# Cross attentions with keys as score rows, and the sums of probabilities on TensorE in the passes without projections

## The diff under test

The scores now have 128 keys as rows and the tokens of four heads as columns (512), so that the probabilities come out in the orientation that the value product reads and are not turned. One pass handles the four heads of a group; there are 8 passes in a layer, of 17 (layer 0) or 16 (layer 1) key tiles each. ScalarE copies each tile of scores to SBUF (KEEP), VectorE keeps a running elementwise maximum (MAX). At the end of a pass the maximum is turned (TURN), reduced, put on a diagonal and spread over all rows by a matmul with ones (ROW). In the next pass VectorE subtracts it (SUB), ScalarE takes the exponential (EXP) and the high half (HI), and GpSimd makes the low half (LO; VectorE in the last pass, LOV). The sums over keys are made in one of two ways. In a pass that also makes projections, GpSimd adds the tiles up (SUM), and a matmul with ones sums the rows (END). In the other passes TensorE multiplies both halves by ones into a PSUM bank of its own (PVS); two banks are left for scores. The queries are projected straight into columns (QA, QB). In layer 0 the passes with key projections are 1, 3 and 5 (3 also values); in layer 1 they are 0 to 6 (1, 3 and 5 also values, 0 the last three steps of values).

```diff
+    for g in range(GROUPS):
+        h = g + 1
+        ahead = h < GROUPS
+        new_keys = ahead and h % per_kv == 0
+        new_values = ahead and h % per_pair == 0
...
+        pe_sums = not (new_keys or new_values or first_values)
+        for i in range(tiles + DELAY):
+            k = i - DELAY
+            scored = ahead and 0 <= k < tiles
...
+            if new_keys and i % 4 == 0 and i // 4 < chunks:
+                plan += [("K", i // 4)]
...
+            if g and i == 2:
+                plan += [("WOA", g - 1, 0), ("WO", g - 1, 1)]
...
+            if values and i >= 4 and i % 2 == 0:
+                plan += [("V", values.pop(0))]
...
+            if scored:
+                plan += [("S", h, k)]
+            if 1 <= i <= tiles:
+                plan += [("HI", g, i - 1)]
+            if i < tiles:
+                plan += [("EXP", g, i)]
+            if scored:
+                plan += [("KEEP", h, k)]
+            if 1 <= i <= tiles:
+                plan += [] if pe_sums else [("SUM", g, i - 1)]
+                plan += [("LO" if ahead else "LOV", g, i - 1)]
+            if i + 1 < tiles:
+                plan += [("SUB", g, i + 1)]
+            if scored:
+                plan += [("MAX", h, k)]
+            if 2 <= i <= tiles + 1:
+                plan += [("PVS" if pe_sums else "PV", g, i - 2)]
+            if i == tiles + 1 and not pe_sums:
+                plan += [("END", g)]
+        if ahead:
+            plan += boundary(g, h, [("V", k) for k in values])   # INV, QA, TURN, QB, NEG, OUT, ROW, SUB 0, QCOL
...
# TensorE
-                    elif kind == "T":
...
-                        for n, tile in enumerate(tiles):
-                            for half in range(2):
-                                mm = pe.transpose(bank[:, (2 * n + half) * P:(2 * n + half + 1) * P],
-                                                  prob[:, 2 * (p % 2) + half, tile * P:(tile + 1) * P], ident)
...
+                        three_passes(pe, dst, [(k_hi[:, k], k_lo[:, k], q_hi[:], q_lo[:])]
+                                     ).then_inc(self.sem("s_full"), 1)
...
+                        pe.wait_ge(self.sem("p_lo"), self.before.get("p_lo", 0) + self.unit(e) + 1)
...
+                        mm = three_passes(pe, banks[:, OUT_BANK, :], [(*v, pt_hi[:, buf, :], pt_lo[:, buf, :])], **edge)
+                        if kind == "PVS":
...
+                            pe.matmul(banks[:, SUM_BANK, :], ones_r[:], pt_hi[:, buf, :], start=(tile == 0), stop=False)
+                            mm = pe.matmul(banks[:, SUM_BANK, :], ones_r[:], pt_lo[:, buf, :], start=False,
+                                           stop=(tile == self.tiles - 1))
...
# ScalarE
-                        nc.scalar.activation(prob[:, slot, o:o + w], banks[:, c, 0:w], ACT.Exp,
-                                             bias=stat[:, slot, 10:11], accum_out=stat[:, slot, c:c + 1]
-                                             ).then_inc(self.sem("exps"), 1)
...
+                        nc.scalar.activation(scores[:, u % SLOTS, :], banks[:, u % SCORE_BANKS, :],
+                                             ACT.Copy).then_inc(self.sem("s_kept"), 1)
...
+                        nc.scalar.activation(s, s, ACT.Exp).then_inc(self.sem("exps"), 1)
...
+                        nc.scalar.activation(pt_hi[:, u % 3, :], scores[:, u % SLOTS, :],
                                              ACT.Copy).then_inc(self.sem("p_hi"), 1)
...
# VectorE
-                        nc.vector.tensor_reduce(stat[:, slot, 5 + c:6 + c], banks[:, c, 0:self.cuts[c]],
-                                                AX.X, ALU.max).then_inc(self.sem("max_step"), 1)
...
+                            ins = nc.vector.tensor_tensor(top[:], top[:], s, ALU.max)
...
+                        nc.vector.tensor_tensor(s, s, banks[:, MAX_BANK, :], ALU.add).then_inc(self.sem("subs"), 1)
...
+                        nc.vector.reciprocal(inv_row[:], banks[:, SUM_BANK, :] if on_pe else self.end_bank
+                                             ).then_inc(self.sem("e_inv"), 1)
...
# GpSimd
+                    if e[0] == "LO":
...
+                        nc.gpsimd.tensor_tensor(pt_lo[:, u % 3, :], scores[:, u % SLOTS, :],
+                                                pt_hi[:, u % 3, :].bitcast(F32), ALU.subtract
+                                                ).then_inc(self.sem("p_lo"), 1)
+                    elif e[0] == "SUM":
...
+                            ins = nc.gpsimd.tensor_tensor(total[:], total[:], s, ALU.add)
```

More of the change, by code:

```diff
@@ L76, in part @@
     return bass.ds(start, size)
[L79 to L199, removed]
-        return o
[L203 to L207, removed]
@@ new lines, with attention_plan, first_scores, boundary @@
+RING = 4
+GROUPS = 8
+SLOTS = 17
+SCORE_BANKS = 2
+SUM_BANK, OUT_BANK, MAX_BANK, WORK_BANKS = 2, 3, 4, (5, 6, 7)
+DELAY = 3
+def attention_plan(layer, tiles, per_kv, per_pair):
+    chunks, value_steps = (tiles + 3) // 4, (tiles + 1) // 2
+    def first_scores(c):
+        units = [(0, k) for k in range(4 * c, min(4 * c + 4, tiles))]
+        return [e for u in units for e in (("S", *u), ("KEEP", *u), ("MAX", *u))]
+    def boundary(g, h, leftover):
+        o = [("INV", g)] if g >= 0 else []
+        if h + 1 < GROUPS:
+            o += [("QA", h + 1)]
+        o += leftover + [("TURN", h)]
+        if h + 1 < GROUPS:
+            o += [("QB", h + 1)]
+        o += [("NEG", h)]
+        if g >= 0:
+            o += [("OUT", g)]
+        o += [("ROW", h), ("SUB", h, 0)]
+        if h + 1 < GROUPS:
+            o += [("QCOL", h + 1)]
+        return o
+    plan, early_values = [], 0
+    if layer == 0:
+        plan += [("WK",), ("CTX", 0), ("WV",)]
+        for c in range(4):
+            plan += [("CTX", c)] if c else []
+            plan += [("K", c), ("V", 2 * c), ("V", 2 * c + 1)]
+            plan += [("QA", 0), ("QB", 0), ("QCOL", 0), ("QHI", 0), ("QLO", 0)] if c == 0 else []
+            plan += first_scores(c)
+        plan += [("K", 4), ("V", 8)] + first_scores(4)
+        early_values = 9
+    else:
+        plan += [("WK",), ("WV",), ("K", 0), ("K", 1), ("V", 0), ("QA", 0), ("QB", 0), ("QCOL", 0), ("QHI", 0),
+                 ("QLO", 0)]
+        for c in range(4):
+            plan += first_scores(c)
+            plan += [("K", c + 2)] if c < 2 else [("WK",)] if c == 2 else []
+            plan += [("V", c + 1)]
+        early_values = 5
+    plan += boundary(-1, 0, [])
+    for g in range(GROUPS):
[3 more added lines that the diff above has]
+        new_values = ahead and h % per_pair == 0
+        values = list(range(value_steps)) if new_values else []
+        first_values = list(range(early_values, value_steps)) if g == 0 else []
+        pe_sums = not (new_keys or new_values or first_values)
+        for i in range(tiles + DELAY):
+            k = i - DELAY
+            scored = ahead and 0 <= k < tiles
+            if i == 1 and ahead:
+                plan += [("QHI", h), ("QLO", h)]
+            if i == 1 and new_values:
+                plan += [("WV",)]
+            if new_keys and i % 4 == 0 and i // 4 < chunks:
+                plan += [("K", i // 4)]
+            if first_values and i % 2 == 0 and first_values[0] <= i // 2 + 1:
+                plan += [("V", first_values.pop(0))]
+            if g and i == 2:
+                plan += [("WOA", g - 1, 0), ("WO", g - 1, 1)]
+            if g and i == 3:
+                plan += [("WO", g - 1, 2), ("WO", g - 1, 3), ("XADD",)]
+            if values and i >= 4 and i % 2 == 0:
+                plan += [("V", values.pop(0))]
+            if i == 14 and h + 1 < GROUPS and (h + 1) % per_kv == 0:
+                plan += [("WK",)]
+            if scored:
[19 more added lines that the diff above has]
+            plan += boundary(g, h, [("V", k) for k in values])
+        else:
+            plan += [("INV", g), ("OUT", g)] + [("WOA", g, 0)] + [("WO", g, j) for j in (1, 2, 3)] + [("XADD",)]
+    return plan
@@ L214 @@
     "WV": {"wv_hi": 2, "wv_lo": 2},
[L215 to L219, removed]
-    "S": {"s_full": 1},
-    "MAX": {"max_step": 1},
-    "NEG": {"neg_max": 1},
+    "QA": {"work": 1, "q_part": 1},
+    "QB": {"q_part": 1},
+    "QCOL": {"q_col": 1},
+    "QHI": {"q_hi": 1},
+    "QLO": {"q_lo": 1},
+    "K": {"work": 1, "k_full": 1, "k_hi": 1, "k_lo": 1},
+    "V": {"work": 1, "v_full": 1, "v_hi": 1, "v_lo": 1},
+    "S": {"s_full": 1},
+    "KEEP": {"s_kept": 1},
+    "MAX": {"s_max": 1},
+    "TURN": {"work": 1, "m_turned": 1},
+    "NEG": {"m_neg": 1, "m_diag": 1},
+    "ROW": {"m_row": 1},
+    "SUB": {"subs": 1},
     "EXP": {"exps": 1},
-    "T": {"t_full": 1, "p_hi": 1, "p_lo": 1},
+    "HI": {"p_hi": 1},
+    "LO": {"p_lo": 1},
+    "LOV": {"p_lo": 1},
+    "SUM": {"sums": 1},
     "PV": {"pv": 1},
[L226 to L229, removed]
-}
-ITEMS = {"WK": 1, "WV": 2, "QMM": 4, "WO": 8}
-T_READ = {"QMM": "q_row", "QTR": "q_col", "V": "v_lo", "T": "p_lo", "NORM": "r_row", "WO": "x_sum"}
```

(182 more changed lines are left out.)

326 lines of the change are left out of this document (123 added, 203 removed).

## The computation

```python
q = query @ Wq                      # 128 tokens x 32 heads x 128; layer 1: + bq
k, v = kv @ Wk, kv @ Wv             # layer 0: 2176 keys (context and the tokens), layer 1: 2048; layer 1: + bkv
scores = einsum(q, k) * 128 ** -0.5 # grouped heads: 8 key heads, 4 query heads to each in layer 1
attn = softmax(scores, axis=-1)     # over the keys
x = x + einsum(attn, v) @ Wo        # layer 1: + bo
```

## The kernel as it stood

| | before |
|---|---|
| median of the runs | 1344.51 us |
| the profiled execution | 1342.59 us, span 1340.8 us |
| TensorE busy | 1258.1 us (94%), 7600 matmul records |
| VectorE busy | 733.5 us (55%) |
| ScalarE busy | 667.9 us (50%) |
| GpSimd busy | 130.1 us (10%) |
| chain of waits, share by engine | PE 83%, DVE 7%, ACT 5%, issue 3% |
| granted TensorE clock, mean | 0.982 of full speed |

### Profiler output for the unedited kernel

How to read it: one execution, slowest core, us unless ns; L and a number is a source line. 1 busy time by engine, 2 the same in 40 slices (tenths; PEclk the granted TensorE clock), 3 DMA queues, 4 the chain that set the end, 5 groups by cost and what they waited for, 6 DMA issues and landing times.

```text
span 1340.8 us, 20172 instructions
## 1 busy us (share of the span) xinstructions
PE 1258.1 (94%) x7600; PEld 1042.7 (78%) x7600; DVE 733.5 (55%) x1568; ACT 667.9 (50%) x1617; POOL 130.1 (10%) x114
## 2 busy tenths in 40 slices
PE   6999999999999897899999999999999877999996
PEld 4988888978978665588889788888978677778772
DVE  5465565446556254235644464456445467778782
ACT  4355454346546244225544453345345447778771
POOL 0000000000002000000000000000000004565560
PEclk9999999999999999999999999999999979999997
DMA  7011111031031546021010310111025266888820
GB/s 238 1 33 40 55 41 56 1 95 40 1 95 62 182 134 215 14 63 40 9 48 1 103 55 1 60 43 56 1 64 191 101 202 242 300 297 294 304 77 9
DMA packets 73772, 129.41 MB, mean 97 GB/s; under 512 B 6712, under 2 KB 19771, under 8 KB 73420
## 3 DMA queue, kind: packets, MB, share of 16 engines
q1 hardware_dynamic: 73676, 128.11, 28.9%
HBM read 127.77 MB, written 0.33 MB: 96 GB/s over the span
## 4 chain that ended last, share of the span: by engine, by line
PE 83%; DVE 7%; ACT 5%; issue 3%; DMA 1%; SPq 0%; POOL 0%; POOLq 0%; DVEq 0%; ACTq 0%
PE banks L479 15%; PE banks L480 14%; PE banks L481 14%; PE banks L690 8%; PE banks L1462 4%; PE banks L637 4%; PE banks L722 4%; PE banks L1522 3%; ACT prob L786 2%; PE banks L985 2%; PE banks L1502 2%; PE banks L1487 1%; PE banks L1488 1%; PE banks L715 1%; PE banks L1492 1%
## 5 line engine op out<-in xcount | busy, mean ns | idle before, releaser
L807 DVE TENSOR_TENSOR pt_lo<-banks,pt_hi 128x512 fp32r<-128x512 f32 (+1 forms) x272 | 182.4, 671 | 159.9 <-ACT pt_hi L794 159.8
L794 ACT ACTIVATE pt_hi<-banks 128x512 fp32r<-128x512 f32 (+1 forms) x272 | 159.6, 587 | 159.7 <-PE banks L690 158.0
L786 ACT ACTIVATE prob<-banks,stat 128x448 f32<-128x448 f32 (+1 forms) x288 | 185.4, 653 | 13.0 <-DVE stat L874 13.0
L868 DVE TENSOR_REDUCE stat<-banks 128x1 f32<-128x448 f32 (+1 forms) x288 | 175.7, 639 | 11.9 <-PE banks L481 11.8
L690 PE MATMUL banks<-const,prob 128*128 128x128 f32 x1056 | 160.8, 274 | 20.5 <-ACT prob L786 16.9
L479 PE MATMUL banks<-pt_hi,v_hi 128*128 128x256 f32 x528 | 174.1, 330 | 2.6 <-DVE heads L902 2.6
L690 PEld LDWEIGHTS banks<-const,prob 128*128 128x128 f32 x1056 | 128.2, 141 | 51.1 <-issue 26.2
L480 PE MATMUL banks<-pt_lo,v_hi 128*128 128x256 f32 x528 | 148.8, 282 | 0.0
L481 PE MATMUL banks<-pt_hi,v_lo 128*128 128x256 f32 x528 | 148.8, 282 | 0.0
L479 PE MATMUL banks<-k_hi,q_hi 128*128 128x448 f32 (+1 forms) x288 | 116.1, 403 | 2.5 <-ACT prob L786 2.5
L479 PE MATMUL banks<-wv_hi,ctx_hi 128*128 128x256 f32 x392 | 111.1, 283 | 2.2 <-DVE wv_lo L807 1.7
(11 more groups left out here) (268 smaller groups left out, 2356.1 us busy)
## 6 DMA issues: line engine op xcount, KB each, us to landing
s_w<-s_in SPq DMA_DIRECT2D x36, 1024.0 KB, 5.5
ring<-Wq SPq DMA_DIRECT2D x64, 256.0 KB, 3.4
ring<-Wo SPq DMA_DIRECT2D x64, 256.0 KB, 3.0
s_w<-s_out SPq DMA_DIRECT2D x16, 1024.0 KB, 5.5
m_wo<-m_wo SPq DMA_DIRECT2D x32, 256.0 KB, 3.0
s_acum<-acum_rows SPq DMA_DIRECT2D x16, 512.0 KB, 6.1
e_w<-e_w SPq DMA_DIRECT2D x6, 1024.0 KB, 9.6
prob<-ctxT SPq DMA_DIRECT2D x4, 896.0 KB, 10.1
```

What stands on the lines that cost most here:

```text
L786: nc.scalar.activation(prob[:, slot, o:o + w], banks[:, c, 0:w], ACT.Exp, bias=stat[:, slot, 10:11], accum_out=stat[:, slot, c:c + 1]).the ...
L794: nc.scalar.activation(pt_hi[:, n % 3, 0:w], bank[:, 0:w], ACT.Copy).then_inc(self.sem("p_hi"), 1)
L807: return nc.vector.tensor_tensor(out, in0, hi.bitcast(F32), ALU.subtract)
L868: nc.vector.tensor_reduce(stat[:, slot, 5 + c:6 + c], banks[:, c, 0:self.cuts[c]], AX.X, ALU.max).then_inc(self.sem("max_step"), 1)
```

## Forecast, written ahead of the run

TensorE bounded the cross attentions before; afterwards GpSimd would stand in the path of every tile. TensorE's savings of 50 us against 48 us in six passes and 20 us elsewhere gave about 18 us slower: 1360 us, range 1315 to 1398.

## On the chip

The kernel now needs 11.0% more time.

The changed kernel takes 1492.94 us (median of four runs, 1490.61 to 1496.20) against 1344.91 us before (median of four): 1.1103 times the time, 95% interval 1.1080 to 1.1126, 148 us slower. The profiled execution took 1493.11 us, with a span of 1491.3 us.

The account below looks back on a forecast made before the run.

Parts of the forecast that it names:

- TensorE's savings, about 50 us: Cross attentions: 1056 transposes (95 us) and wider value products (10) saved, sums (45) and maxima/row spreading (10) added; about 50 back.
- GpSimd's two operations a tile, 2.6 us: In every tile's path, SUM and LO on GpSimd cost about 2.6 us a tile, 42 to 45 us a pass.
- the 48 us built on it: Six passes projecting keys and no whole set of values: GpSimd pace plus turn, 8 us over TensorE's need each.
- some 8 us at 0.6 to 0.7 us a step: Turn between passes: GpSimd idles through last scores, KEEP, MAX, TURN, reduction, ROW, SUB and EXP, some 8 us.
- In the other ten the turn is mostly covered: Ten passes outside the six: query and output products mostly cover the turn, leaving 2 us each.
- ScalarE stays just below: ScalarE's three operations a tile, near 1.9 us, stay just below being the bound.
- 20 us for ten turns "with the first pass's start": The ten other passes' turns at 2 us each, together with the first pass's start, cost 20 us.

## Review

### Why the prediction was wrong

The forecast was 1360 us, slower by 18, in a range of 1315 to 1398; it is slower by 148. A pass is the work on one group of four heads over all keys, a turn the change from one pass to the next. The main cause of the measured outcome is that TensorE, which before was idle for 41 of 960 us in the attentions, now waits at the end of chains over three engines: its idle time grew by 147.6 us in all while its busy time stayed. Taken away one by one, the links cost: the reciprocal in the turn between passes 48 us, the order in which ScalarE and VectorE round projections 45 us (measured with the other three away), the addition of probabilities on GpSimd 39 us, the late split of the context 11 us. With all four away the kernel takes 1344.8 us, 1.001 times the kernel before. The kernels without the reciprocal or the addition leave out the division or the sums over keys: their times price these links, and no complete kernel reached them.

- **TensorE's savings, about 50 us: right, and hidden.** With the four links away TensorE is busy 1212.5 us, 45.6 us less than before. In the change itself busy time is 1261.0 us, as before. Part of the reason is seen in the traces: a product behind a wait has a longer record (0.50 us against 0.40 us), and the mean granted clock is 0.950 where it was 0.982. By these means TensorE stood at the lower level, 1.2 GHz, for some 150 us of the span where it was 48 us, worth up to 50 us of work at 2.4 GHz (an estimate: with two levels, a mean of 0.950 over 1491.3 us leaves 149 us at the lower one, 0.982 over 1340.8 us leaves 48 us, and half of the 101 us between them is lost). The start of layer 0, below, shows how.
- **GpSimd's two operations a tile, 2.6 us: the price was right, the 48 us built on it too small.** They come every 2.5 us. The prediction gave 8 us over TensorE's need to each of six passes that project keys and no whole set of values. With the addition nearly gone 39 us came back in the median, and in the traces all of it in these six passes (367 us together with the change, 321 us without the addition). But such a pass took 58.7 us with the change, where TensorE's own work is about 42 us (an estimate by its pace in the timeline): 17 us over and not 8. With the addition nearly gone it took 51.3 us, with all four links away 47.3 us. The Trainium skill's GPSIMD Engine Reference, section Engine selection, has elementwise work on two inputs about twice as slow there as on VectorE; the traces agree, 1.30 us against 0.69 us for the subtraction of 128x512.
- **The turn, which the prediction put at "some 8 us at 0.6 to 0.7 us a step": this step failed.** The list of steps left out the reciprocal, which VectorE takes between the last maximum and the reduction of the maxima. The kernel before takes its reciprocals on 128x2 (0.17 us), the change on 128x512: 3.35 us, where a copy of the same size takes 0.69 us. It was the largest single term, 48 us, and the prediction had nothing for it. Nor were the turns outside the six passes covered: with a copy in its place a pass with keys and values fell from 81.4 to 75.7 us and one without projections from 43.8 to 41.8 us.
- **"In the other ten the turn is mostly covered", 2 us a pass: failed most for the four that project a whole set of values.** Here the prediction summed each engine's work, took the largest and added the 2 us. These passes took 81.4 us with TensorE's own work at about 66 us (by its pace of 0.23 us for 512 columns and 0.12 us for 256; an estimate from the timeline). What it did not read is the order in the queues: on ScalarE the rounding of a projection stands ahead of the high half and the exponential of the step, and waits for a product that takes TensorE 2.7 to 2.9 us. In this stretch of such a pass ScalarE waits for the product, then does the rounding and six operations in a row, while GpSimd and so TensorE's next value product wait for the first of the six, the high half:

```profile
942.50 0.59 ACT L764 ACTIVATE scores<-banks 128x512 f32<-128x512 f32 x1
945.85 0.60 ACT L755 ACTIVATE v_hi<-banks 128x512 fp32r<-128x512 f32 x1 [2.75 <-PE banks L468]
946.34 0.62 ACT L775 ACTIVATE pt_hi<-scores 128x512 fp32r<-128x512 f32 x1
946.87 0.62 ACT L769 ACTIVATE scores<-scores 128x512 f32<-128x512 f32 x1
```

  Rounding later on ScalarE and VectorE, with TensorE's order untouched, gave 45 us back, in the traces 25 us of it in these four passes and 21 us in the six that project keys. How much of it is ScalarE's order alone was not measured. Making the low half on VectorE in place of GpSimd, with the order left as it was, gave 24 us, so the slow last step has a part in the same waits. "ScalarE stays just below" was right as a sum (29 to 35 us of work in passes of 58 to 81 us), and beside the point.
- **20 us for ten turns "with the first pass's start": too small for the start.** Layer 0's first 99 us hold 70 us of TensorE time. The split of each block of the context stood behind the scores of the block before. By 5 us stretches (TensorE busy, ..., granted clock) the wait is followed by half the clock, that is 1.2 GHz:

```profile
35.00:40.00 5.00, 1.19 (x4) 0.65 (x2) 2.72 (x3) 2.99 (x3) 0.00 (x0) 0.84 0.00 0
40.00:45.00 5.00, 3.91 (x9) 3.13 (x10) 0.94 (x1) 0.00 (x0) 0.00 (x0) 0.50 0.00 0
45.00:50.00 5.00, 5.00 (x37) 4.69 (x36) 0.83 (x2) 1.20 (x2) 0.00 (x0) 0.91 0.00 0
```

  The Trainium skill's page TensorE: Matmul & The Clock Gate, section HAM oscillation — how this bites in real kernels, says that waiting between products brings the lower clock back; the trace agrees, 0.50 in the stretch that follows 3.8 us of idle time in five. Splitting earlier gave 11 us and not more, since the split then stands in VectorE's way to the score banks: TensorE's wait for the split fell by 14.7 us, that for the running maximum rose by 6.6 us.

What is left open: with the four links away TensorE still idles 46 us more than in the kernel before, of which 26.4 us are waits for the low half and 12.6 us for output weights; these were not taken apart. That the sums on TensorE in the passes without projections are a gain by themselves was not tried; those passes, 44 us each and 29 us the last of a layer, are the ones in which TensorE idles least.

### What to carry to other kernels

When a kernel whose bound engine never waits is put into another order, sum the chain that each of its waits hangs on, step by step and with every instruction on it, before the work of the engines: here all engines had room on average, and 148 us were lost between them. An instruction whose width the change multiplies has a new price, and it matters most where the next phase waits behind it; a division that only the output needs can stand behind the steps that the next pass needs (not tried here in that form). In a queue that keeps its order, a step that waits for a long product should not stand ahead of the short steps that feed the engine making that product.

### What the runs showed of the hardware that was not expected

A reciprocal of 128x512 floats takes VectorE 3.35 us, 4.9 times a copy of that size (0.69 us), and 20 times the 128x2 reciprocals of the kernel before (0.17 us). The Trainium skill's page VectorE: DVE Perf Modes, section First, the fixed hardware budget, says that a reciprocal is made of divide operations with a repeat count of 8; no run here shows that mechanism. Of GpSimd's 384 operations on 128x512 in the attentions 15 took 1.36 to 1.75 us and the others 1.25 to 1.34 us; 12 of the 15 came right behind a wait and three (1.74 and 1.75 us) did not, and no run shows why.
